# A second buffer for the marks of a block, and its values made behind the rank

## What was changed

The marks get two buffers, used in turn by the block's parity. The two `values` of block d + 2 move from their places between the one-hots of the cells to the end of the round, behind `keep_ranks`; by then the marks of block d + 3 have been made in the other buffer. To make room, the one-hots of the leftover path (`first_hot`, `more_hot`) now share memory with the cell and slot one-hots, and `pair_numbers` lies in another tensor.

```diff
+        left_hots = shared[:, SLOTS * JT * D:SLOTS * JT * D + 3 * more_cols].bitcast(F16).rearrange("p (r j n) -> p r j n", r=3, j=JT)
+        first_hot, more_hot = [left_hots[:, 0], left_hots[:, 1]], left_hots[:, 2]
...
+        pair_numbers = graph_buf(P, BF16).rearrange("p (n t) -> p n t", t=2)
...
-        marks_buf = fixed_buf(WIN * SC // 2, BF16).rearrange("p (g s t) -> p g s t", g=WIN // 2, t=2)
+        marks_bufs = [fixed_buf(WIN * SC // 2, BF16).rearrange("p (g s t) -> p g s t", g=WIN // 2, t=2) for r in range(2)]
...
-                    def values(b, q, first=False):
+                    def values(b, par, q, first=False):
...
-                        v.tensor_tensor(values_buf[:, q], marks_buf, in_pairs(window_ends[:, q], SC), ALU.mult)
+                        v.tensor_tensor(values_buf[:, q], marks_bufs[par], in_pairs(window_ends[:, q], SC), ALU.mult)
...
                     cell_hots(d, dr, 3, 1)
-                    if bucket:
-                        values(d + 2, 0)
                     if not last:
                         cell_hots(d + 1, 1 - dr, 0, 0)
-                    if bucket:
-                        values(d + 2, 1)
                     if not last:
                         cell_hots(d + 1, 1 - dr, 0, 1)
                     if bucket:
-                        hit(d + 2)
+                        hit(d + 2, dr)
                         codes(d + 3, coming)
                         halve(d + 2)
                     if not last:
                         cell_hots(d + 1, 1 - dr, 1, 0)
                     if bucket:
                         window_sum(d + 2)
-                        marks(d + 3)
+                        marks(d + 3, 1 - dr)
                         rank(d + 2, window)
                         keep_ranks(d + 2, window)
+                        for q in range(2):
+                            values(d + 2, dr, q)
```

More of the change, by code:

```diff
@@ L139, in build @@
         row_scale = graph_buf(NBLK)
+        more_cols = JT * P // 2
         hot_cols = UNIT * P // 2
@@ L149, in build @@
                     for j in range(3)]
+        left_hots = shared[:, SLOTS * JT * D:SLOTS * JT * D + 3 * more_cols].bitcast(F16).rearrange("p (r j n) -> p r j n", r=3, j=JT)
+        first_hot, more_hot = [left_hots[:, 0], left_hots[:, 1]], left_hots[:, 2]
+        assert SLOTS * JT * D + 3 * more_cols <= 4 * hot_cols + 3 * third_cols
         hits = graph_buf(WIN * SC // 2, BF16).rearrange("p (g s t) -> p g s t", g=WIN // 2, t=2)
@@ L179, in build @@
         behind = PARTS * NBLK * D // 2
[L180 to L185, removed]
+        fixed = [behind]
         def fixed_buf(n, dt=F32):
@@ L191, in fixed_buf @@
             return v if dt == F32 else v.bitcast(dt)
-        pair_numbers = fixed_buf(P, BF16).rearrange("p (n t) -> p n t", t=2)
         cell_cols = CELLS * P // 2
@@ L812, in _, with prefix @@
                     break
-                def prefix(b, c, first=False):
+                def prefix(b, par, c, first=False):
                     if c == 0:
@@ L823, in prefix @@
                     nc.tensor.matmul(psPrefix[:, 0:CHUNK].rearrange("p (g t) s -> p g t s", t=2), less_upper,
-                                     marks_buf[:, g:g + CHUNK // 2, 0:NB].rearrange("p g s t -> p g t s"), start=True, stop=True, skip_group_check=True)
+                                     marks_bufs[par][:, g:g + CHUNK // 2, 0:NB].rearrange("p g s t -> p g t s"), start=True, stop=True, skip_group_check=True)
                     for t in reversed(range(reach - 1)):
                         nc.tensor.matmul(psPrefix[:, t + 1:reach], less_ones[:],
-                                         marks_buf[:, g + t // 2, 0:NB, t % 2].unsqueeze(1).to_broadcast([P, reach - 1 - t, NB]),
+                                         marks_bufs[par][:, g + t // 2, 0:NB, t % 2].unsqueeze(1).to_broadcast([P, reach - 1 - t, NB]),
                                          start=False, stop=True, skip_group_check=True)
@@ L885, in rounds @@
                             if bucket and q == 3:
-                                prefix(d + 2, 3)
+                                prefix(d + 2, dr, 3)
                         aggregate(q, BATCHES * d + q, d, dr, first)
                         if layer == 0 and bucket and q < 5:
-                            prefix(d + 2, (0, 1, 2, 4, 5)[q])
+                            prefix(d + 2, dr, (0, 1, 2, 4, 5)[q])
                 if layer == 0:
                     for c in range(CHUNKS):
-                        prefix(0, c, first=True)
+                        prefix(0, 0, c, first=True)
                     pe.wait_ge(dis_back, 16)
@@ L904, in _ @@
                     for c in range(CHUNKS):
-                        prefix(1, c)
+                        prefix(1, 1, c)
                     pe.wait_ge(product_out, 2 + NBLK)
@@ L1253, in codes, with marks @@
                         v.tensor_scalar(window_codes, code[:, window], base_code[:, bass.ds(b, 1)], None, ALU.subtract).then_inc(codes_made, 1)
-                    def marks(b):
+                    def marks(b, par):
                         gate(dve, codes_made, b + 1)
-                        v.tensor_tensor(marks_buf, in_pairs(window_codes, SC), number_pairs(WIN // 2, SC), ALU.is_equal).then_inc(marks_made, 1)
+                        v.tensor_tensor(marks_bufs[par], in_pairs(window_codes, SC), number_pairs(WIN // 2, SC), ALU.is_equal).then_inc(marks_made, 1)
                     def ends(b, window):
                         v.tensor_copy(window_ends, ends1[:, :, window]).then_inc(ends_now, 1)
-                    def values(b, q, first=False):
+                    def values(b, par, q, first=False):
                         if q == 0:
@@ L1270, in values, with hit @@
                                 gate(dve, slots_summed, 3 * b)
-                        v.tensor_tensor(values_buf[:, q], marks_buf, in_pairs(window_ends[:, q], SC), ALU.mult)
-                    def hit(b):
+                        v.tensor_tensor(values_buf[:, q], marks_bufs[par], in_pairs(window_ends[:, q], SC), ALU.mult)
+                    def hit(b, par):
                         gate(dve, prefix_kept, CHUNKS * b + CHUNKS)
@@ L1277, in hit @@
                         v.tensor_tensor(hits.rearrange(by_chunk, c=CHUNKS), near[:, :, 0:CHUNK // 2].rearrange("p c g s t -> p c g (s t)"),
-                                        marks_buf.rearrange(by_chunk, c=CHUNKS), ALU.mult).then_inc(hits_made, 1)
+                                        marks_bufs[par].rearrange(by_chunk, c=CHUNKS), ALU.mult).then_inc(hits_made, 1)
                     def halve(b):
@@ L1310, in _ @@
                     codes(0, window0)
-                    marks(0)
+                    marks(0, 0)
                     ends(0, window0)
-                    values(0, 0, first=True)
-                    values(0, 1, first=True)
+                    values(0, 0, 0, first=True)
+                    values(0, 0, 1, first=True)
                     dve.wait_ge(dis_turned, 1)
@@ L1331, in _ @@
                 if layer == 0:
-                    hit(0)
+                    hit(0, 0)
                     halve(0)
@@ L1335, in _ @@
                     codes(1, window1)
-                    marks(1)
+                    marks(1, 1)
                     rank(0, window0)
@@ L1440, in _ @@
                     ends(1, window1)
-                    values(1, 0)
-                    values(1, 1)
+                    values(1, 1, 0)
+                    values(1, 1, 1)
                     cell_hots(0, 0, 1, 0, first=True)
                     (window2,) = load_windows(2, 1)
-                    hit(1)
+                    hit(1, 1)
                     codes(2, window2)
@@ L1448, in _ @@
                     window_sum(1)
-                    marks(2)
+                    marks(2, 0)
                     (window1,) = load_windows(1, 1)
```

## The computation

```python
src, dst, norm = _gcn_norm(edge_index, n)      # 206250 edges in, sorted by dst; loops added

def conv(z, W, b):
    h = z @ W
    msg = h[src] * norm[:, None]
    return jax.ops.segment_sum(msg, dst, num_segments=n) + b
z = jax.nn.relu(conv(x, W1, b1))
z = conv(z, W2, b2)
```

## Baseline

| | before |
|---|---|
| time, median of 3 runs | 3385.07 us (3382.36 to 3385.26) |
| the profiled execution | 3384.06 us |
| its span | 3382.4 us |
| TensorE matmul busy | 2749.5 us, 81% |
| VectorE busy | 1592.2 us, 47% |
| ScalarE busy | 891.7 us, 26% |
| stretch 300 to 1500 us (block loop and its lead-in): TensorE, VectorE, ScalarE busy | 1100.14, 830.77, 528.36 us |
| granted TensorE clock in that stretch | 0.98 of full |

### One profiled run, no edit

How to read it: one execution, slowest core, us unless ns; L and a number is a source line. 1 busy time by engine, 2 the same in 40 slices (tenths; PEclk the granted TensorE clock), 3 DMA queues, 4 the chain that set the end, 5 groups by cost and what they waited for, 6 DMA issues and landing times.

```text
span 3382.4 us, 69974 instructions
## 1 busy us (share of the span) xinstructions
PE 2749.5 (81%) x22420; PEld 2227.8 (66%) x22421; DVE 1592.2 (47%) x2638; ACT 891.7 (26%) x1708; POOL 255.3 (8%) x316
## 2 busy tenths in 40 slices
PE   3866999999999999996999996520899999999930
PEld 3754777777777777765888885520577777777720
DVE  9977767667676767743000002643322222222234
ACT  1325444444444444462000002200122222222200
POOL 0000000000000000000000000047000000000046
PEclk9977999999999999997999998555899999999965
DMA  3000111111111111112555555412100101110035
GB/s 103 0 1 36 68 68 68 66 67 71 65 68 65 68 66 69 71 36 82 151 151 149 150 151 169 185 54 104 33 32 33 33 33 33 33 33 33 33 88 149
DMA packets 151699, 250.73 MB, mean 74 GB/s; under 512 B 19484, under 2 KB 140304, under 8 KB 150468
## 3 DMA queue, kind: packets, MB, share of 16 engines
q1 hardware_dynamic: 136400, 209.68, 19.1%
q0 software_dynamic: 15264, 40.61, 3.8%
HBM read 137.37 MB, written 112.84 MB: 74 GB/s over the span
## 4 chain that ended last, share of the span: by engine, by line
PE 62%; issue 14%; DVE 13%; DVEq 4%; POOL 3%; DMA 2%; ACT 1%; ACTq 0%; POOLq 0%; SPq 0%
PE ps L869 23%; PE ps L988 15%; PE ps L1005 8%; PE ps L840 3%; PE ps L826 3%; PE ps L852 2%; POOL expert_lists L558 2%; PE ps L997 2%; PE ps L791 2%; DVE late L1371 2%; DMA w<-expert_rows,ring_i 2%; PE ps L830 2%; DVE hid L1271 2%; DVE late L1288 2%; DVE late L1306 1%
## 5 line engine op out<-in xcount | busy, mean ns | idle before, releaser
L869 PE MATMUL ps<-w 128*128 128x256 f16 x9604 | 1116.4, 274 | 29.4 <-DVE w L1357 29.1
L869 PEld LDWEIGHTS ps<-w 128*128 128x128 f16 x9604 | 929.0, 98 | 144.9 <-issue 29.3
L988 PE MATMUL ps<-w,tiles 128*128 x1696 | 507.4, 452 | 2.8 <-DVE hid L1644 2.2
L1371 DVE TENSOR_TENSOR late<-late,w 128x1792 bf16<-128x1792 bf16 (+1 forms) x392 | 383.3, 989 | 205.3 <-PE ps L852 160.6
L988 PEld LDWEIGHTS ps<-w,tiles 128*128 128x128 f32 x1696 | 321.9, 190 | 156.0 <-issue 5.3
L691 ACT CAST w<-ps 128x896 f16<-128x896 f32 x343 | 310.5, 906 | 208.5 <-PE ps L852 192.5
L659 ACT ACTIVATE tiles<-ps 128x392 bf16<-128x392 f32 x294 | 185.3, 630 | 477.9 <-PE ps L830 477.9
L1005 PE MATMUL ps<-late,hid 114*128 x1272 | 293.9, 381 | 1.7 <-DVE tiles L1657 1.7
L1644 DVE TENSOR_TENSOR hid<-hid,ps 128x684 f32<-128x684 f32 x106 | 91.9, 867 | 430.2 <-PE ps L997 419.7
L1382 DVE SCALAR_TENSOR_TENSOR acc<-acc,late,ps 128x256 f32 (+1 forms) x98 | 46.8, 478 | 511.4 <-PE ps L869 511.4
L852 PE MATMUL ps<-late 128*128 128x128 bf16 x2401 | 211.2, 228 | 64.9 <-DVE late L1371 64.9
(11 more groups left out here) (216 smaller groups left out, 2668.7 us busy)
## 6 DMA issues: line engine op xcount, KB each, us to landing
cells<-w SPq DMA_DIRECT2D x343, 224.0 KB, 1.9
w<-cells SPq DMA_DIRECT2D x343, 224.0 KB, 2.5
tiles<-expert_lists SPq DMA_DIRECT2D x106, 128.0 KB, 2.0
expert_rows<-tiles POOLq DMA_DIRECT2D x106, 128.0 KB, 2.0
w<-in_w SPq DMA_DIRECT2D x2, 5472.0 KB, 22.1
acc<-in_x SPq DMA_DIRECT2D x1, 6144.0 KB
w<-in_x SPq DMA_DIRECT2D x1, 6144.0 KB
out_rows<-acc SPq DMA_DIRECT2D x48, 128.0 KB, 2.5
```

Source lines behind the costliest of these rows:

```text
L869: mm = nc.tensor.matmul(psSum[dr], cells[q][:, c], parts[:, part, q * CELLS + c], start=q == 0 and c == 0 and part == 0, stop=q == BATCHES ...
L988: mm = nc.tensor.matmul(ps[:, 2 * a + c, 0:HH], xT[:, r, k], w13[:, a, k, bass.ds(e * HP + c * HH, HH)], start=k == 0, stop=k == KC - 1)
L1371: ins = v.tensor_tensor(cell_hot[u % 2][a][:, 0:cells_of // 2], at.unsqueeze(2).to_broadcast([P, cells_of // 2, P, 2]), pair_numbers.unsqu ...
```

## Measured

Run time went up by 4.8%.

The changed kernel takes 3545.86 us (median of 4 runs, 3543.89 to 3547.54) where the kernel before takes 3384.74 us on the same chip: a ratio of 1.0477, 95% interval 1.0459 to 1.0495. That is 161 us more; the prediction was 73 us more. The profiled execution's span is 3542.7 us, and the work in it is the same.

What follows compares the result with a forecast made beforehand. The prediction took TensorE's wait for VectorE's end of round as the bound: 1.2 us net plus half a microsecond of slower TensorE, taken as 1.6 us in 47 rounds, about 75 us, giving 3458 us, range 3424 to 3500.

Steps and rivals of the forecast that it cites:

- the values cost nothing ahead of the hit: Block loop, VectorE: two values of 1.09 us each cost nothing there; the first filled idle time, the second ran before the prefix.
- taking them away brings the hit no earlier: Block loop, VectorE: without the second value the hit still waits for the last prefix chunk, which TensorE makes no earlier.
- the two values would lie between the hit and the next round's first one-hot: Block loop, VectorE's end of round: behind the rank both values count, about 2.2 us a round.
- the gap of 0.58 or 1.37 us ahead of that one-hot: VectorE's idle time for issue alone: the values can run over it, giving back 1.0 us a round.
- The net: VectorE's end of round: 2.2 us for the values less 1.0 of covered issue time, 1.2 us a round.
- TensorE's wait: TensorE's standstill for the next round's first one-hot: growing from 1.77 us in the cited round to some 2.5 in all.
- The term that was mis-sized: TensorE from one-hot to hit: the long form, 18.37 us against 17.36, in all rounds, half a microsecond more on average.
- The sum: Whole block loop: VectorE's net and TensorE's longer stretch together make 1.6 us a round, about 75 us in 47 rounds.
- The other side: Second value, not prefix, held the hit: hit 1.09 us earlier, slow rounds vanish, near 3366 us; chance of faster 0.04.

## Looking back

### Why the prediction had the direction but less than half of the size

The main cause of the 161 us is the clock of TensorE. The two values behind the rank hold up the first one-hot of the next round, TensorE waits 2.7 us for it in every round, and then, in nearly every round, works 6.5 us at a granted clock of 0.51. That makes 99 of the 161 us; the other 62 are the longer way on VectorE itself. With the wait filled by matmuls whose results nothing reads, and VectorE's chain left as it was, the changed kernel took 3437.88 us in place of 3545.86: all 108 us that it loses to the clock were gone, some 11 of which the kernel before loses too.

- That the values cost nothing ahead of the hit (the operation that picks each edge's prefix), and that taking them away brings the hit no earlier, was right. In the changed kernel VectorE stands still 0.91 us a round ahead of the hit, until ScalarE has copied the last prefix chunk. With TensorE kept busy the hit came 17.36 us after the one-hot, as in the undisturbed rounds of the kernel before.
- That the two values would lie between the hit and the next round's first one-hot, and that the gap of 0.58 or 1.37 us ahead of that one-hot, in which VectorE waited for issue alone, would be covered, was right. The net was forecast at 1.2 us a round and measured at 1.32: the values take 2.02 us, and 0.27 us of new issue time stands ahead of the first one. With TensorE kept busy this part stood alone: 52 us above the kernel before, which itself has the 11 us of clock loss.
- That TensorE's wait would grow to 2.5 us in every round was near: 2.69 us.
- The term that was mis-sized is what TensorE loses behind the wait. The prediction took one record of before, a round that was 1.0 us longer behind a wait of 1.77 us, as the form that all rounds would have, and counted half a microsecond a round, 24 us in all. It measured 2.1 us a round, 99 us; the 75 us between them are most of the 88 us by which the forecast fell short. Two readings were wrong in it. The kernel before had the longer form in only 11 of 46 rounds, not in every other one, so less of this loss was already in its time than assumed; that is some 12 of the 75 us. And a wait of 2.7 us does not give the same drop as one of 1.77: the lower clock held for 6.5 us and not 3.3, and the stretch from the one-hot to the hit grew by 2.35 us and not by 1.0; that is the other 63.
- The sum was also slightly off: its terms of 1.2 and 0.5 us make 1.7 us a round, 80 us in 47 rounds, where 1.6 and 75 were taken. Those 5 us are a small part of the miss.
- The other side that was named, a hit held by the value ahead of it and a time near 3366 us, did not occur: the hit was held by the prefix.
- The second buffer and the moved one-hots had been given no cost, and have none: with the values back in their places, and all buffers as changed, the kernel took 3386.57 us beside 3385.52 for the kernel before.

What the clock costs is not in proportion to the work moved. With only one of the two values behind the rank the kernel took 3385.45 us, no more than before: that value cost some 8 us on VectorE, and the clock dropped in 4 rounds in place of 11, which gave about 7 back. The second value brings all 161 us. The Trainium skill's page "TensorE: Matmul & The Clock Gate", section "What's actually happening", has the clock at half or at full speed and at nothing between. The traces agree: the same 14 matmuls took 3.19 us at a granted clock of 0.51 and 1.69 at 1.00, a ratio of 1.9, and 2.33 us where the clock rose in their midst.

What stays open is why a wait of 1.77 us is followed by a drop in some rounds and not in others: in 11 of 22 such rounds before, in 4 of 22 with one value behind the rank. It is not the length of the wait, which was 1.76 to 1.79 us in all of them. Nor does it look like chance: before, the drop came in every second of these rounds without exception, and with one value in every fifth or sixth. No run here shows what sets that distance.

### What to carry to other kernels

Where one engine stands still once a round for another, ask whether a moved operation lies inside that wait's chain: work that was free in another gap costs its full time there, beyond the issue time it can cover (one value was covered, the second was not). Then price the wait on TensorE twice, once as the time it stands still and once as the time at the lower clock behind it; here the second was the larger, 99 us against 62. Before a rare record, such as a round that took 1.0 us longer, is taken as the form of all rounds, count over the whole loop how often it comes and what stood before it.

### What the runs showed that was not expected

- 22 matmuls of 256 columns, into a corner of PSUM (the memory of TensorE's results) that nothing reads, made the changed kernel 108 us faster. The granted clock over the loop rose from 0.88 to 1.00.
- VectorE's gap ahead of a round took in a whole operation of 1.09 us at a price of 0.33 us in one kind of round and none in the other. In the kernel before, the chain of the profile shows in that gap the load of the window's registers: 0.54 us in the one kind of round; in the other 0.87 us, with instructions of the loop itself ahead of it. Ahead of the first of two values, which waits on three semaphores, 0.27 us of issue time appeared; the second value alone, which waits on none, started 0.08 or 0.09 us after the copy of the rank had started, where the first of the two took 0.45.
